# Turning the attention's exponentials with 8 full-array transposes instead of 16 half-height ones

## The chip, the cores and the metric

One core of one Trainium2 chip runs the whole program. The metric is the device time of one execution in microseconds. The kernel before takes 3098.49 us (median of three runs, 3095.78 to 3099.0).

## The reference

Eight images of 512 channels and 32 x 32 pixels pass through two layers, each with a residual and a group normalisation ahead of it. Layer 0 is full self-attention over the 1024 pixels with 8 heads of 64. Layer 1 is a deformable attention in windows of 8 x 8 pixels. The change touches layer 0 alone:

```
def _L0_conv_ref(x, Wqkv, bqkv, Wout, bout):      # x: (8, 512, 32, 32)
    xs = x.reshape(b, c, seq).transpose(0, 2, 1)   # seq = 1024
    qkv = xs @ Wqkv + bqkv
    q, k, v = heads(...)                           # (b, 8, 1024, 64)
    scores = einsum('bhqd,bhkd->bhqk', q, k) / sqrt(64)
    attn = softmax(scores, axis=-1)
    out = einsum('bhqk,bhkd->bhqd', attn, v)
    out = out.transpose(0, 2, 1, 3).reshape(b, seq, c) @ Wout + bout

x = x + L0(group_norm(x))
x = x + L1(group_norm(x))                          # deformable window attention with an MLP bias
```

Everything is computed in fp32. Products that need the full precision are split into a high and a low half and multiplied three times.

## The kernel before

The program is written by hand for each engine: PE (TensorE), ACT (ScalarE), DVE (VectorE), POOL and the DMA queues run their own lists of instructions, and semaphores tie them together. The order of each list is that of the code.

For each of the eight images the attention runs in 32 steps (`STEPS`). Step n handles one pair of heads (n // 8) and one block of 128 queries (n % 8). In a step and for each head h of the pair:

- `scores` (L629) makes the scores of 128 queries against 1024 keys in one of two double banks of PSUM: six matmuls per head with 64 contraction rows. The two heads lie on the two halves of the array's rows.
- DVE takes the negated row maximum (`neg_max`, L1389). ACT writes the exponentials to SBUF in `exps` (`PB`, L1069), queries on the partitions and keys along the row.
- `turn` (L649) transposes these exponentials on PE, so that the keys lie on the partitions. It writes to the double bank `TB` (PSUM banks 4 and 5), the only one for both heads.
- `copy_turned` brings `TB` to SBUF (`exps_turned`, `PT`): ACT for head 0 (L1079), DVE for head 1 (L1398). PE may write `TB` again only when this copy is done (`t_free`).
- `value_product` (L664) multiplies `exps_turned` by the values, once for two steps.

PE's list in step n is: scores of step n+1, turn of head 0, a filler, turn of head 1. The filler is a `piece` (L689) of the projection of the next pair's queries and keys (n = 0 and the odd n up to 21), both halves of a value product (even n from 2 to 20) or one half of it (from n = 22 on). From n = 22 on smaller blocks of layer 1 of the image before are mixed in, and DVE normalises the next image.

The array can be used as a whole (128 rows by 128 columns) or in parts. A row of the profile names the shape ahead of the operand: 64*128 for scores and turns, 128*64 for value products, 128*128 for pieces and all other transposes. One turn before is 16 transposes: for each of 8 blocks of 128 keys one for the queries 0 to 63 and one for 64 to 127, each written to its own bank of `TB`.

## Time and profile before

| | before |
|---|---|
| median of three runs | 3098.49 us |
| the profiled execution | 3095.78 us |
| its span (first to last instruction) | 3094.0 us |
| PE busy | 2826.2 us (91%) |
| DVE busy | 2207.2 us (71%) |
| ACT busy | 1657.7 us (54%) |
| mean granted PE clock | 0.966 of full speed |

The page of the profile gives busy times by engine, the span in 40 slices, the chain of work that ended last and the costliest groups of instructions. PE's busy time counts overlapping matmuls once; the end of a matmul in these records is modelled, so the distance from one start to the next is the better measure of what PE spends. In the timeline, instructions of one line that follow each other are merged into one row with their count.

### The profile page before, as it was taken

How to read it: one execution, taken by the hardware profiler on the slowest of the kernel's cores; microseconds unless marked ns; L12 is line 12 of the kernel's file. 1: busy time of each engine (PE TensorE's matmuls, PEld its weight loads, DVE VectorE, ACT ScalarE, POOL GpSimd, SP SyncE). 2: the span in 40 equal slices, each digit the busy share in tenths (PEclk: the TensorE clock that was granted, in tenths of full speed). 3: DMA queues.
4: the chain of work that ended last, by engine and by line, in shares of the span. 5: the costliest groups of instructions: out<-in, count | busy, mean ns of one | idle time of the engine just before them, and what ended most of it. 6: DMA issues, size and time to landing. Idle time of an engine off the chain costs nothing.

```text
span 3094.0 us, 59663 instructions
## 1 busy us (share of the span) xinstructions
PE 2826.2 (91%) x24696; PEld 1964.6 (63%) x24696; DVE 2207.2 (71%) x2934; ACT 1657.7 (54%) x2429; POOL 197.0 (6%) x157
## 2 busy tenths in 40 slices
PE   6999799999999999899999999999998999998858
PEld 5666576756766577665776667665676756765434
DVE  5666677687775787767867777668777587775746
ACT  2563465374663755535654556536465375663624
POOL 0000020000200002000020001100020000200200
PEclk9999899999999999999999999999999999998968
DMA  5123013311134011340123211332113311104040
GB/s 196 51 59 110 28 33 90 116 58 52 37 80 165 6 54 37 102 145 28 37 62 119 93 42 32 64 123 79 44 38 86 121 51 52 37 12 169 14 105 28
DMA packets 141534, 221.10 MB, mean 71 GB/s; under 512 B 77713, under 2 KB 96660, under 8 KB 137396
## 3 DMA queue, kind: packets, MB, share of 16 engines
q1 hardware_dynamic: 136596, 190.03, 19.8%
q10 hardware_dynamic: 4672, 27.26, 3.6%
q8 instruction: 199, 3.26, 0.7%
q14 instruction: 67, 0.55, 0.1%
HBM read 162.40 MB, written 54.84 MB: 70 GB/s over the span
## 4 chain that ended last, share of the span: by engine, by line
PE 71%; DVE 16%; issue 4%; DMA 3%; ACT 3%; SPq 1%; another core or an unknown queue 0%; ACTq 0%; DVEq 0%; POOL 0%
PE banks L673 12%; PE banks L613 10%; PE banks L642 9%; PE banks L660 8%; PE banks L603 6%; PE banks L852 5%; PE banks L715 4%; PE banks L862 3%; DVE neg_max L1389 3%; PE banks L853 3%; PE banks L854 3%; DVE exps_turned L1398 3%; DMA point_outputs_dram<-point_outputs 2%; PE banks L825 2%; DVE qk_halves L1567 1%
## 5 line engine op out<-in xcount | busy, mean ns | idle before, releaser
L1389 DVE TENSOR_REDUCE neg_max<-banks 128x1 f32<-128x1024 f32 x512 | 601.4, 1216 | 91.1 <-PE banks L642 90.3
L1069 ACT ACTIVATE exps<-banks,neg_max 128x1024 f32<-128x1024 f32 x512 | 566.6, 1113 | 46.7 <-DVE neg_max L1389 46.5
L1079 ACT ACTIVATE exps_turned<-banks 128x1024 f32<-128x1024 f32 x256 | 262.3, 1025 | 579.8 <-PE banks L660 569.4
L1398 DVE COPY exps_turned<-banks 128x1024 f32<-128x1024 f32 x256 | 313.1, 1223 | 324.7 <-PE banks L660 310.5
L642 PE MATMUL banks<-qk_halves 64*128 64x512 f32 x3072 | 440.3, 418 | 72.1 <-ACT exps L1069 49.2
L673 PE MATMUL banks<-exps_turned,values 128*64 128x256 f32 x4096 | 480.0, 384 | 0.8 <-issue 0.8
L660 PEld LDWEIGHTS banks<-ident,exps 64*128 64x128 f32 x8192 | 312.1, 140 | 215.4 <-issue 190.1
L660 PE MATMUL banks<-ident,exps 64*128 64x64 f32 x8192 | 367.4, 229 | 43.8 <-DVE exps_turned L1398 38.7
L642 PEld LDWEIGHTS banks<-qk_halves 64*128 64x128 f32 x3072 | 296.9, 192 | 124.4 <-issue 88.7
L673 PEld LDWEIGHTS banks<-exps_turned,values 128*64 128x64 f32 x4096 | 279.7, 137 | 138.3 <-issue 4.0
L1567 DVE SCALAR_TENSOR_TENSOR qk_halves<-banks,qk_halves 128x1024 fp32r<-128x1024 f32 x256 | 301.6, 1217 | 85.6 <-ACT qk_halves L1118 85.4
L613 PE MATMUL banks<-x_hi,wqk_ring 128*128 128x512 f32 x992 | 340.0, 406 | 0.0
L1118 ACT ACTIVATE qk_halves<-banks 128x1024 fp32r<-128x1024 f32 x256 | 249.2, 1023 | 147.5 <-PE banks L833 128.2
L852 PE MATMUL banks<-qk_halves,mlp_w_hi 128*128 128x512 f32 x512 | 233.1, 455 | 28.4 <-ACT exps L1134 21.6
L613 PEld LDWEIGHTS banks<-x_hi,wqk_ring 128*128 128x128 f32 x992 | 188.5, 190 | 44.5
L1583 DVE TENSOR_SCALAR exps<-banks,mlp_b 128x512 f32<-128x512 f32 x256 | 189.9, 745 | 31.9 <-PE banks L854 24.8
L852 PEld LDWEIGHTS banks<-qk_halves,mlp_w_hi 128*128 128x128 f32 x512 | 98.3, 192 | 177.3 <-ACT exps L1134 125.6
L853 PE MATMUL banks<-qk_halves,mlp_w_hi 128*128 128x512 f32 x512 | 205.2, 401 | 0.0
L854 PE MATMUL banks<-qk_halves,mlp_w_lo 128*128 128x512 f32 x512 | 204.3, 399 | 0.0
L613 PE MATMUL banks<-x_lo,wqk_ring 128*128 128x512 f32 x496 | 195.5, 394 | 0.0
L715 PE MATMUL banks<-wv_halves,x_hi 128*128 128x512 f32 x512 | 168.8, 411 | 18.4 <-DVE x_lo L1360 18.4
L1134 ACT ACTIVATE exps<-banks,mlp_b 128x512 f32<-128x512 f32 x256 | 168.4, 693 | 28.9 <-PE banks L854 28.4
(181 smaller groups left out, 3344.2 us busy)
## 6 DMA issues: line engine op xcount, KB each, us to landing
wqk_ring<-wqk_split SPq DMA_DIRECT2D x62, 512.0 KB, 4.3
wo_halves<-wo_split_dram SPq DMA_DIRECT2D x8, 2048.0 KB, 7.6
exps_turned<-in_x SPq DMA_DIRECT2D x32, 512.0 KB, 5.5
x_dram<-exps SPq DMA_DIRECT2D x32, 512.0 KB, 2.6
exps_turned<-x_dram SPq DMA_DIRECT2D x32, 512.0 KB, 6.2
out<-exps_turned SPq DMA_DIRECT2D x32, 512.0 KB, 2.8
recips_b<-recips_dram SPq DMA_DIRECT2D x240, 64.0 KB, 3.5
x_image<-in_x ACTq DMA_DIRECT2D x14, 1024.0 KB, 14.2
```

The source lines that it names most:

```text
L613: mm = pe.matmul(dst, weights[:, a, k], half[:, k, c:c + 512], start=(k == 0 and a == 0 and half is XH), stop=(k == CT - 1 and a == 1))
L642: mm = pe.matmul(slot(("s", 2 * n + h, i))[:, 512 * c:512 * c + 512], QK[rows, p % 2, a, P * j:P * j + P], QK[rows, p % 2, b, 512 * c:512 ...
L660: mm = pe.transpose(TB[:, r, kt * D:kt * D + D], PB[rows, 2 * h + n % 2, kt * P:(kt + 1) * P], IDENT[rows, rows])
L673: mm = pe.matmul(OB[D * h:D * h + D, 0:256], V[:, kt, hc:hc + D], PT[:, u % 2, h, kt], start=(kt == 0), stop=(kt == KT - 1))
L715: mm = pe.matmul(slot(("v", n, i))[:, 512 * s:512 * s + 512], half[:, k, P * tt:P * tt + P], WV[:, a, k], start=(k == 0 and half is XH and ...
L852: pe.matmul(h2_bank(c), W2H[:], h1_hi_half(u)[:, cols], start=True, stop=False)
L853: pe.matmul(h2_bank(c), W2H[:], h1_lo_half(u)[:, cols], start=False, stop=False)
L854: pe.matmul(h2_bank(c), W2L[:], h1_hi_half(u)[:, cols], start=False, stop=True)\
L1069: freed(act.activation(PB[:, 2 * h + n % 2], slot(("s", m, i)), ACT.Exp, bias=NM[:, m:m + 1], accum_out=SS[:, m:m + 1]), ("s", m, i))
L1389: dve.tensor_reduce(NM[:, m:m + 1], slot(("s", m, i)), AX.X, ALU.max, negate=True).then_inc(mx, 1)
L1398: dve.tensor_copy(PT[:, n // 2 % 2, 1, :, P * j:P * j + P].rearrange("p k (r q) -> p k r q", r=2), TB.rearrange("p r (k q) -> p k r q", k= ...
L1567: freed(dve.scalar_tensor_tensor(out=h1_lo_half(u), in0=slot(("h1", u, j)), scalar=0.0, in1=h1_hi_half(u).bitcast(F32), op0=ALU.max, op1=A ...
```

## The change

`turn` issues one transpose per block of 128 keys over all 128 queries, 8 in all, each 128 x 128 with the whole identity as the moving operand. Blocks 0 to 3 go to bank 4 and blocks 4 to 7 to bank 5. The two copies read `TB` accordingly; what they write to `exps_turned` is the same data at the same places, in runs of 128 elements instead of 64.

```diff
                 for kt in range(KT):
-                    for r in range(2):
-                        rows = slice(D * r, D * r + D)
-                        mm = pe.transpose(TB[:, r, kt * D:kt * D + D],
-                                          PB[rows, 2 * h + n % 2, kt * P:(kt + 1) * P], IDENT[rows, rows])
+                    mm = pe.transpose(TB[:, kt // 4, kt % 4 * P:kt % 4 * P + P],
+                                      PB[:, 2 * h + n % 2, kt * P:(kt + 1) * P], IDENT[:])
                 mm.then_inc(t_full, 1)
...
-                act.activation(PT[:, n // 2 % 2, 0, :, P * j:P * j + P].rearrange("p k (r q) -> p k r q", r=2),
-                               TB.rearrange("p r (k q) -> p k r q", k=KT), ACT.Copy).then_inc(t_free[0], 1)
+                act.activation(PT[:, n // 2 % 2, 0, :, P * j:P * j + P],
+                               TB.rearrange("p s (k q) -> p (s k) q", k=4), ACT.Copy).then_inc(t_free[0], 1)
...
-                dve.tensor_copy(PT[:, n // 2 % 2, 1, :, P * j:P * j + P].rearrange("p k (r q) -> p k r q", r=2),
-                                TB.rearrange("p r (k q) -> p k r q", k=KT)).then_inc(t_free[1], 1)
+                dve.tensor_copy(PT[:, n // 2 % 2, 1, :, P * j:P * j + P],
+                                TB.rearrange("p s (k q) -> p (s k) q", k=4)).then_inc(t_free[1], 1)
```

On PE nothing changes its place; a turn is a row of 8 where it was one of 16. Steps 1 and 2 of image 0 before, from the turn of head 1 (`exps` turned through `ident`, L660), over the scores (L642), to the value product (L673):

```order
L660 MATMUL banks<-ident,exps 128x64 x16
L642 MATMUL banks<-qk_halves 128x512 x12
L660 MATMUL banks<-ident,exps 128x64 x16
L673 MATMUL banks<-exps_turned,values 64x256 x16
L660 MATMUL banks<-ident,exps 128x64 x16
L642 MATMUL banks<-qk_halves 128x512 x12
```

The same place after the change:

```order
L658 MATMUL banks<-ident,exps 128x128 x8
L642 MATMUL banks<-qk_halves 128x512 x12
L658 MATMUL banks<-ident,exps 128x128 x8
L671 MATMUL banks<-exps_turned,values 64x256 x16
L658 MATMUL banks<-ident,exps 128x128 x8
L642 MATMUL banks<-qk_halves 128x512 x12
```

The neighbours of each turn are the ones it had.

## Rows read from the trace of the kernel before

**Rows 1.** The page: PE's busy time; the granted clock in 40 slices, in tenths.

```profile
PE 2826.2 (91%) x24696; PEld 1964.6 (63%) x24696; DVE 2207.2 (71%) x2934; ACT 1657.7 (54%) x2429; POOL 197.0 (6%) x157
...
PEclk9999899999999999999999999999999999998968
```

**Rows 2.** The page: the chain that ended last, by line, share of the span.

```profile
PE banks L673 12%; PE banks L613 10%; PE banks L642 9%; PE banks L660 8%; PE banks L603 6%; PE banks L852 5%; PE banks L715 4%; PE banks L862 3%; DVE neg_max L1389 3%; PE banks L853 3%; PE banks L854 3%; DVE exps_turned L1398 3%; DMA point_outputs_dram<-point_outputs 2%; PE banks L825 2%; DVE qk_halves L1567 1%
```

**Rows 3.** Stretches of image 3: length; busy PE, PEld, DVE, ACT, POOL; clock; DMA.

```profile
1106.00:1242.00 136.00, 134.21 (x1442) 98.51 (x1438) 103.00 (x125) 88.27 (x139) 20.48 (x16) 0.99 0.16 35
1242.00:1310.00 68.00, 59.61 (x768) 43.04 (x766) 53.57 (x87) 38.25 (x60) 1.02 (x1) 1.00 0.34 81
```

**Rows 4.** Timeline of two steps of image 3: start, length in us, engine, line.

```profile
1163.12 0.71 PE L660 MATMUL banks<-ident,exps 64*128 64x64 f32 x16
...
1166.39 0.39 PE L613 MATMUL banks<-x_hi,wqk_ring 128*128 128x512 f32 x1
...
1166.70 0.71 PE L660 MATMUL banks<-ident,exps 64*128 64x64 f32 x16
...
1167.23 1.64 PE L642 MATMUL banks<-qk_halves 64*128 64x512 f32 x12
...
1168.83 0.71 PE L660 MATMUL banks<-ident,exps 64*128 64x64 f32 x16
...
1169.47 3.67 PE L673 MATMUL banks<-exps_turned,values 128*64 128x256 f32 x32
...
1173.08 0.71 PE L660 MATMUL banks<-ident,exps 64*128 64x64 f32 x16
...
1173.60 1.64 PE L642 MATMUL banks<-qk_halves 64*128 64x512 f32 x12
1173.83 1.22 DVE L1398 COPY exps_turned<-banks 128x1024 f32<-128x1024 f32 x1 [2.04 <-PE banks L660]
...
1175.20 0.71 PE L660 MATMUL banks<-ident,exps 64*128 64x64 f32 x16
```

**Rows 5.** Groups by form: count, busy us, mean ns of one, idle before.

```profile
L660 PE MATMUL banks<-ident,exps 64*128 64x64 f32 x8192 | 367.4, 229 | 43.8 <-DVE exps_turned L1398 38.7 <-ACT exps_turned L1079 4.3 <-issue 0.2
...
L1398 DVE COPY exps_turned<-banks 128x1024 f32<-128x1024 f32 x256 | 313.1, 1223 | 324.7 <-PE banks L660 310.5 <-remote 11.6 <-issue 0.5
...
L817 PE MATMUL banks<-ident,pixels 128*128 128x128 f32 x256 | 34.8, 290 | 9.7 <-DVE qk_halves L1373 6.2 <-ACT normed L1272 3.6
...
L1437 DVE COPY pixels<-banks 128x1024 f32<-128x1024 f32 x14 | 17.1, 1224 | 1.0 <-PE banks L806 0.2
```

**Rows 6.** Timeline of three places with full-array transposes.

```profile
1263.84 0.66 PE L751 MATMUL banks<-ident,pixel_weights 128*128 128x128 f32 x4
1264.43 0.71 PE L660 MATMUL banks<-ident,exps 64*128 64x64 f32 x16
...
1437.18 0.39 PE L854 MATMUL banks<-qk_halves,mlp_w_lo 128*128 128x512 f32 x1
...
1437.42 1.03 PE L817 MATMUL banks<-ident,pixels 128*128 128x128 f32 x8
...
1450.20 0.38 PE L907 MATMUL banks<-ident,probabilities 128*128 128x128 f32 x2
1450.34 0.48 PE L613 MATMUL banks<-x_hi,wqk_ring 128*128 128x512 f32 x1
```

**Rows 7.** Timeline of PE in image 3's steps 23 to 31, idle time in brackets.

```profile
1246.75 1.66 PE L642 MATMUL banks<-qk_halves 64*128 64x512 f32 x12 [1.18 <-issue]
1248.22 0.69 PE L660 MATMUL banks<-ident,exps 64*128 64x64 f32 x16
...
1261.32 0.71 PE L660 MATMUL banks<-ident,exps 64*128 64x64 f32 x16 [1.16 <-DVE exps_turned L1398]
...
1300.84 0.73 PE L715 MATMUL banks<-wv_halves,x_hi 128*128 128x512 f32 x2 [1.20 <-DVE x_lo L1360]
```

**Rows 8.** Timeline of DVE there.

```profile
1264.53 0.73 DVE L1536 COPY sampled<-banks 64x64 f32<-64x64 f32 x4 [1.10 <-PE banks L751]
```

## Prediction

> **What bounds the kernel now.** I read the page's busy shares first: TensorE (PE) is busy 91% of the 3094.0 us span, and the granted clock is 8 to 9 tenths in all 40 slices [rows 1]. The chain of waits comes next: its first four lines are PE's in the attention (L673 value products, L613 projections, L642 scores, L660 the turns) with 12 + 10 + 9 + 8 = 39% of the span, and L660 alone holds 8% [rows 2]. So PE time around L660 is the thing to price, and the question is in how many places PE is really the one that everything waits for.
>
> The table by stretches answers that for image 3. From the first turn to that of step 22 (1106 to 1242 us) PE is busy 134.21 of 136.00 us. From there to the last turn (1242 to 1310) it is busy 59.61 of 68.00, and DVE 53.57 [rows 3]. The first 22 of an image's 32 steps are bound by PE, the last ten only in part.
>
> The timeline shows one step of each kind [rows 4]. Step n is: scores of step n+1, turn of head 0, filler, turn of head 1. The filler is a piece of the next projection (12 of the 22 steps: n = 0 and the odd ones) or a value product (the even n from 2 to 20, 10 steps). From turn to turn of head 0 the piece step takes 1168.83 - 1163.12 = 5.71 us and the product step 1175.20 - 1168.83 = 6.37 us. A turn's start lies 0.64 us before the next operation where that has another array shape (1168.83 to 1169.47) and 0.52 us where scores follow, which are 64 rows by 128 columns as the turn is (1173.08 to 1173.60). Scores to turn takes 1.60 us.
>
> **The turn itself.** Before, 16 transposes of 64 x 128 stand in 0.71 us. One lasts 0.23 [rows 5], so their starts are (0.71 - 0.23)/15 = 32 ns apart on average: one on the upper and one on the lower half of the rows each 64 ns, the two side by side. Now there are 8 of 128 x 128. The trace holds this very form elsewhere: eight of L817 take 1.03 us, two of L907 0.38, four of L751 0.66 [rows 6]. Six more cost 1.03 - 0.38 = 0.65, so the starts are 0.109 us apart and the last one lasts 0.27; L751, which comes straight after another array shape, has 0.66 - 0.27 - 3 x 0.109 = 0.06 more before its second. So the starts of a turn will spread over 7 x 0.109 = 0.76 us (0.82 after a change of shape) in place of 0.48. Half as many instructions, but each streams twice the columns, and nothing runs beside it any more.
>
> **The edges.** A full-array operation that follows a full-array one costs little: L907's two transposes start 0.14 us before the projection behind them, that is 0.109 and then 0.03 [rows 6]. Leaving full shape for another: L751's four start 0.59 us before the L660 behind them, that is 0.06 + 3 x 0.109 + 0.20 [rows 6]. Entering from L613 costs 1166.70 - 1166.39 = 0.31 us when the turn is half-height [rows 4], and 1437.42 - 1437.18 = 0.24 us (L854 to L817) when both are full [rows 6]. What the trace does not have is scores (half-height) followed by a full-height turn. The nearest rows: 0.31 for a change of shape behind 512 columns, and from 1246.75 to 1248.22, where nothing else held the turn, 1.47 us for scores to turn in the same shape [rows 7]. The starts of the scores spread over 1.64 - 0.39 = 1.25, so I take 1.25 + 0.31 = 1.56 us, with ends 1.47 and 1.75 (another 0.2, what leaving the full shape costs).
>
> The Trainium skill, page "TensorEngine Tiling (Array Packing)", section "Key Properties", says that a change of tiling mode drains TensorE. The 0.31 against 0.24 above and the 0.20 against 0.03 agree with it. By that rule the edges from the scores into the first turn and from the second turn into the scores are new drains in every step, and a piece step loses the two around its piece.
>
> **Sum for the first 22 steps.** Product step: turn 0 from 0.64 to 0.59 + 4 x 0.109 = 1.03, +0.39; turn 1 from 0.52 to 1.03, since scores now have another shape, +0.51; scores to turn 1.60 to 1.56, -0.04; together +0.86. Piece step: turn 0 from 0.64 to 0.82 + 0.03 = 0.85, +0.21; piece to turn 1 from 0.31 to 0.24, -0.07; turn 1 from 0.52 to 0.76 + 0.20 = 0.96, +0.44; -0.04; together +0.54. Per image 10 x 0.86 + 12 x 0.54 = 15.1 us.
>
> Is 1.60 us a PE time at all? DVE's copy of the turned tile starts 0.75 us after its turn, takes 1.22 and lets the next turn go 0.15 later (1173.08, 1173.83, 1175.20 [rows 4]): today this loop of 2.12 us decides. With the longer turn it becomes 0.75 + 0.28 + 0.05 + 1.22 + 0.15 = 2.45 us (0.05 for the longer last transpose), against 0.96 + 1.56 = 2.52 on PE. PE decides by 0.07, so nothing is hidden there. Some of the image's waits will be swallowed, though: the steps without waits would make 12 x 5.71 + 10 x 6.37 = 132.2 us, and 136.0 are measured [rows 3], so 3.8 us are waits for others. I take 1.5 of them off (between 0 and 3.8): 13.6 us.
>
> **The last ten steps.** They carry half a product each and wait for DVE or ACT. I went through them with this price. Step 22: its second turn ends before a wait of 1.18 us [rows 7], +0.1. Step 23: scores, turn 0, ACT's copy, ACT's exps and the next scores hang together without slack, +0.5. Step 24: DVE works without a break until the turn at 1261.32, which waited 1.16 us for it [rows 7], 0. Steps 25, 26, 29: DVE stands idle for a small transposed block that sits behind turn 0 and half a product (1.10 us at 1264.53, [rows 8]), so turn 0 counts and turn 1 does not, +0.39 each. Steps 27 and 28: both turns less a wait of 0.4 and 0.2, +0.5 and +0.4. Step 30: the values of the next image wait 1.20 us for DVE's x_lo [rows 7], 0. Step 31: +0.65, as PE is full after it. Together 3.3 us (ends: 1.5, only the certain ones, and 8, all ten at 0.8).
>
> **The copies.** ACT and DVE read and write the same 1024 elements, now in runs of 128 instead of 64. DVE's present copy takes 1223 ns and a copy of a plain 128 x 1024 tile, L1437, 1224 [rows 5]. Runs of 64 cost nothing now, so longer runs give nothing: 0 (between -1 and +1 us in all).
>
> **Total.** (13.6 + 3.3) x 8 images = 135 us on the profiled execution's 3095.8 us: 3231 us. That execution is the fastest of three, 2.7 us under their median, so against the median of 3098.5 it is +4.3%. The bounds: (15.1 - 3.8 + 1.5) x 8 = 102 gives 3198, (15.1 + 8) x 8 = 185 gives 3281.
>
> **Rivals.**
> - *Most of it is hidden.* DVE and ACT bind more of the steps than the chain shows, and waits take the added PE time. For it: DVE is busy 103.00 of 136.00 us there and one DVE wait is already what starts a turn. Against it: PE's 134.21 of 136.00. If only half the steps of the first part pay: 8 x (7.5 + 1.5) = 72, 3168 us.
> - *Faster.* TensorE is paced there by its instructions, of which a turn has half as many. If a full transpose took the 32 ns that a half one takes now, a turn would shrink by 8 x 0.032 = 0.26 us; two turns -0.52; against it the new edges of a product step (+0.05 + 0.17 - 0.04 = +0.18) and of a piece step (-0.12 - 0.07 + 0.17 - 0.04 = -0.06). Per image 10 x -0.34 + 12 x -0.58 = -10.4 us, 8 images -83: 3013 us. It decides from a spacing below about 50 ns. Against it stands 109 ns in L817 and L751 with operands of the same type and size. The Trainium skill, page "TensorEngine Tiling (Array Packing)", section "Instruction Overhead", gives about 60 cycles of overhead per matmul; by it the old turn of 16 pays twice what the new one does, the direction of this rival. The same section's sentence also has one column cost as much as 60, which would leave 64 columns at their own length and the rival without its gain.
> - *The edges cost more, or the clock falls.* With 1.75 us for scores to turn, 8 x 32 x 0.19 = 49 us come on top: 3280. If the granted clock fell to 0.95 in the attention, about 200 us an image, it would be another 80: 3310. Against it: it is 0.99 and 1.00 in both stretches [rows 3] and PE gets fewer pauses.
> - *The change does not do what it says*, and the transposes are split in two again: no change. The order of instructions shows 8 for 16.
>
> **Chances.** Forecast case (3190 to 3285 us) 0.82; mostly hidden 0.08; dearer 0.05; faster 0.04; no change 0.01. The predicted time is 3231 us. The range 3185 to 3285 us holds the first with both bounds. A measurement tells 0.2% here, some 6 us: faster 0.04, within 0.01, slower 0.95.
>
> **What would show it.** In the changed profile: 4096 transposes in place of 8192, eight of them in about 1.03 to 1.09 us; product steps of 7.2 us and piece steps of 6.25 us in the middle of an image; scores to turn 1.56 us with no idle before the turn; an image's attention longer by 17 us (13.6 in the first part, 3.3 in the second); DVE's copy at 1223 ns. I would be wrong if the spacing came out under 109 ns, if the first part's steps stayed near 5.7 and 6.4 us, or if the turn still waited for DVE's copy in most steps.

## The result and the profile after

The changed kernel takes 3207.42 us (median of four runs, 3202.72 to 3211.99); the kernel before, run beside it, 3098.74 (3095.78 to 3107.9). The ratio is 1.035 [1.032, 1.037]. The change makes the program 109 us slower; 3231 us was forecast, with 3185 to 3285 as the range.

The page of the profile after, in the order busy times, granted clock, chain by line:

```profile
PE 3000.6 (94%) x20600; PEld 2107.4 (66%) x20600; DVE 2205.4 (69%) x2934; ACT 1656.9 (52%) x2429; POOL 196.1 (6%) x157
...
PEclk9999899999999999999999999999999999998968
...
PE banks L658 14%; PE banks L671 13%; PE banks L642 12%; PE banks L613 11%; PE banks L603 5%; PE banks L850 4%; PE banks L713 4%; PE banks L860 3%; PE banks L851 3%; PE banks L852 3%; DMA point_outputs_dram<-point_outputs 3%; PE banks L823 2%; SPq L474 2%; DVE qk_halves L1565 1%; DVE neg_max L1387 1%
```

The turn, now L658, is the first line of the chain with 14% of 3208.6 us, about 450 us. It was fourth with 8% of 3094.0, about 250 us [rows 2]. PE is busy 94% of the span in place of 91, with 4096 instructions fewer [rows 1]. The 40 slices of the clock are the same.

Groups by form (count, busy, mean ns of one, idle before):

```profile
L658 PE MATMUL banks<-ident,exps 128*128 128x128 f32 x4096 | 559.3, 280 | 15.4 <-DVE exps_turned L1396 14.6
...
L1396 DVE COPY exps_turned<-banks 128x1024 f32<-128x1024 f32 x256 | 313.5, 1225 | 425.0 <-PE banks L658 422.0 <-issue 1.3
```

The turn's busy time went from 367.4 to 559.3 us and its idle time from 43.8 to 15.4 [rows 5]. DVE's copy takes 1225 ns, 1223 before.

Image 3 again, cut at the same two places as [rows 3], the first turn and that of step 22:

```profile
1149.68:1299.23 149.55, 149.40 (x1090) 111.73 (x1088) 103.23 (x126) 88.01 (x139) 20.29 (x16) 0.99 0.12 31
1299.23:1370.76 71.53, 67.10 (x600) 49.08 (x598) 53.06 (x85) 38.04 (x60) 1.02 (x1) 0.98 0.29 77
```

The first stretch grew from 136.0 to 149.55 us, and PE now pauses for 0.15 us in it where it had paused for 1.8. The same work of DVE (103 us) lies beside a longer one. The timeline of two steps (start, length in us) is the counterpart of [rows 4]:

```profile
1218.27 1.09 PE L658 MATMUL banks<-ident,exps 128*128 128x128 f32 x8
1219.30 3.67 PE L671 MATMUL banks<-exps_turned,values 128*64 128x256 f32 x32
1222.90 1.09 PE L658 MATMUL banks<-ident,exps 128*128 128x128 f32 x8
1223.92 1.66 PE L642 MATMUL banks<-qk_halves 64*128 64x512 f32 x12
1225.51 1.09 PE L658 MATMUL banks<-ident,exps 128*128 128x128 f32 x8
1226.36 0.48 PE L613 MATMUL banks<-x_hi,wqk_ring 128*128 128x512 f32 x1
...
1228.97 0.39 PE L613 MATMUL banks<-x_hi,wqk_ring 128*128 128x512 f32 x1
1229.20 1.03 PE L658 MATMUL banks<-ident,exps 128*128 128x128 f32 x8
1230.17 1.67 PE L642 MATMUL banks<-qk_halves 64*128 64x512 f32 x12
1231.77 0.33 PE L658 MATMUL banks<-ident,exps 128*128 128x128 f32 x1
```

A product step is 1225.51 - 1218.27 = 7.24 us (6.37 before), a piece step 1231.77 - 1225.51 = 6.26 (5.71 before). From a turn to a product it is 1.03, to a piece 0.85, from a piece to a turn 0.23, from a turn to scores 1.02 and 0.97, from scores to a turn 1.59 and 1.60. (The last row is cut off by the end of the stretch shown.)

Where the 114.6 us between the two profiled spans lie, added up over the eight images from the starts of the turns (the start of the program, ahead of the first turn, has the 0.2 us that are missing):

| part of an image, sum of 8 | before | after | difference | forecast |
|---|---|---|---|---|
| first 22 steps | 1101.8 | 1193.7 | +91.9 | +109 |
| last ten steps | 531.7 | 549.5 | +17.8 | +26 |
| between the attentions and behind the last | 1391.3 | 1396.0 | +4.7 | 0 |

### The profile page after: what moved, and what is told of

Its sections match the earlier page's. It is cut to its first block, busy times and chain, and to the rows that moved or that the text cites. A ratio compares the mean times of both kernels' runs of the same rounds, so it can differ in the third digit from the quotient of the medians.

```text
span 3208.6 us, 51471 instructions
## 1 busy us (share of the span) xinstructions
PE 3000.6 (94%) x20600; PEld 2107.4 (66%) x20600; DVE 2205.4 (69%) x2934; ACT 1656.9 (52%) x2429; POOL 196.1 (6%) x157
## 4 chain that ended last, share of the span: by engine, by line
PE 80%; DVE 9%; DMA 4%; ACT 2%; issue 2%; SPq 2%; DVEq 0%; POOL 0%; ACTq 0%
PE banks L658 14%; PE banks L671 13%; PE banks L642 12%; PE banks L613 11%; PE banks L603 5%; PE banks L850 4%; PE banks L713 4%; PE banks L860 3%; PE banks L851 3%; PE banks L852 3%; DMA point_outputs_dram<-point_outputs 3%; PE banks L823 2%; SPq L474 2%; DVE qk_halves L1565 1%; DVE neg_max L1387 1%
## 5 line engine op out<-in xcount | busy, mean ns | idle before, releaser
L1077 ACT ACTIVATE exps_turned<-banks 128x1024 f32<-128x1024 f32 x256 | 262.7, 1026 | 714.4 <-PE banks L658 714.4
L1396 DVE COPY exps_turned<-banks 128x1024 f32<-128x1024 f32 x256 | 313.5, 1225 | 425.0 <-PE banks L658 422.0
L658 PE MATMUL banks<-ident,exps 128*128 128x128 f32 x4096 | 559.3, 280 | 15.4 <-DVE exps_turned L1396 14.6
L658 PEld LDWEIGHTS banks<-ident,exps 128*128 128x128 f32 x4096 | 455.0, 142 | 174.5 <-issue 135.7
L642 PE MATMUL banks<-qk_halves 64*128 64x512 f32 x3072 | 439.8, 419 | 53.3 <-ACT exps L1067 39.6
L642 PEld LDWEIGHTS banks<-qk_halves 64*128 64x128 f32 x3072 | 287.3, 190 | 138.2 <-issue 98.5
L850 PE MATMUL banks<-qk_halves,mlp_w_hi 128*128 128x512 f32 x512 | 235.2, 459 | 31.0 <-ACT exps L1132 24.9
```

The source lines that it names most:

```text
L642: mm = pe.matmul(slot(("s", 2 * n + h, i))[:, 512 * c:512 * c + 512], QK[rows, p % 2, a, P * j:P * j + P], QK[rows, p % 2, b, 512 * c:512 ...
L658: mm = pe.transpose(TB[:, kt // 4, kt % 4 * P:kt % 4 * P + P], PB[:, 2 * h + n % 2, kt * P:(kt + 1) * P], IDENT[:])
L850: pe.matmul(h2_bank(c), W2H[:], h1_hi_half(u)[:, cols], start=True, stop=False)
L1396: dve.tensor_copy(PT[:, n // 2 % 2, 1, :, P * j:P * j + P], TB.rearrange("p s (k q) -> p (s k) q", k=4)).then_inc(t_free[1], 1)
```

## The experiments

Twelve experiments were made in three groups, each group on another chip and with runs of the kernel before beside it. The kernel before took 3122.14 us in the first group (3114 to 3135, 12 runs), 3123.49 in the second (3110 to 3133, 16 runs) and 3112.09 in the third (3106 to 3117, 7 runs), against 3098.74 beside the changed kernel. The ratios below are always with the kernel before of the same group. "Steps" are the medians from turn 0 to turn 0 over steps 8 to 20 of all images, product and piece; "first part" is the sum of the first 22 steps over eight images, as in the table above.

| kernel | us | ratio | steps | turn 1 to next turn 0 | first part |
|---|---|---|---|---|---|
| before | 3098.7 | | 6.37, 5.71 | 2.13 | 1101.8 |
| after | 3207.4 | 1.035 [1.032, 1.037] | 7.24, 6.26 | 2.61 | 1193.7 |
| serial_halves | 3210.6 | 1.027 [1.024, 1.031] | 6.94, 6.30 | 2.42 | 1188.3 |
| head0_full | 3170.6 | 1.015 [1.012, 1.018] | 6.75, 6.05 | 2.27 | 1155.1 |
| head1_full | 3138.6 | 1.005 [1.003, 1.007] | 6.75, 5.95 | 2.51 | 1136.0 |
| act_copies | 3101.3 | 0.993 [0.991, 0.995] | 6.25, 5.60 | 2.02 | 1120.0 |
| before_again | 3124.2 | 1.001 [0.999, 1.003] | 6.37, 5.72 | 2.13 | 1124.1 |
| after_again | 3214.6 | 1.029 [1.026, 1.033] | 7.24, 6.26 | 2.61 | 1193.3 |
| head0_again | 3172.2 | 1.016 [1.013, 1.019] | 6.75, 6.05 | 2.24 | 1152.6 |
| head1_again | 3138.7 | 1.005 [1.003, 1.007] | 6.75, 5.94 | 2.51 | 1137.7 |
| extra_waits | 3452.8 | 1.110 [1.108, 1.111] | 8.27, 7.33 | 2.72 | 1366.4 |
| before_waits | 3362.3 | 1.081 [1.079, 1.083] | 7.53, 6.98 | 3.20 | 1295.1 |
| split_copy | 3067.6 | 0.986 [0.984, 0.988] | 6.20, 5.54 | 2.00 | 1080.1 |
| act_copies_again | 3085.8 | 0.992 [0.990, 0.995] | 6.25, 5.60 | 2.02 | 1099.2 |

### One half after the other

The kernel before, with its 16 half-height transposes in another order: all eight of the upper half of the rows first, then the eight of the lower half.

```diff
-                for kt in range(KT):
-                    for r in range(2):
+                for r in range(2):
+                    for kt in range(KT):
```

> The kernel before with the same 16 half-height transposes per turn, but first the eight of queries 0 to 63 and then the eight of 64 to 127, so that neighbours use the same half of the array and no two run side by side. Shape, drains and copies stay as before. Theory A (my prediction's reading: a transpose costs what its moving columns stream, 128 columns 0.109 us, and pairs of 64 ran side by side): a half-height one alone takes about 0.055 us, a turn's starts spread over 15 x 0.055 = 0.83 us instead of 0.48, +0.35 per turn, PE-bound steps +0.7, about +15 us an image, 3098.7 to about 3200 us, ratio 1.03. Theory B (the load of 128 columns of weights sets the 0.109 us, whatever streams): 0.109 each, 1.64 us a turn, +1.16 per turn, ratio 1.15 to 1.2. Theory C (issue of instructions sets 32 ns each): nothing changes, ratio 1.00.

Measured: 3210.55 us, near theory A and far from B and C. The starts of a turn spread over 0.76 to 0.79 us in place of 0.49, and the steps grew by 0.57 and 0.58 us. By the medians of the single intervals, the starts within one half lie 62 ns apart, and three pairs in the middle, where one half follows the other, only 5 to 7 ns; the average over the 15 intervals is 51 to 53. In the kernel before (turns of head 1) a pair starts within 3 ns and the next pair 59 later, so a pair takes the same 62 ns as one transpose alone. That is why 16 small transposes fit into 0.49 us: two neighbours in the list use different rows of the array at the same time. A whole one takes 109. The full-array form gives up this pairing and gets nothing for it but fewer instructions.

Two things are not taken apart. Each half of the rows also writes its own bank of PSUM, so rows and banks change together here; the full-array turn changes its bank after the fourth transpose and keeps its 109 ns there. And a half-height transpose has half the columns to stream and half the rows to load, so the run does not tell which of the two makes it 62 ns instead of 109. The plain full-array matmuls of L761, which stream only 64 columns, also start 111 to 112 ns apart; so 64 columns alone do not make an operation short.

Of the 0.57 us of a step, turn 0 has 0.27. The other 0.30 lies between turn 1 and the next turn 0 (2.42 in place of 2.13), where DVE's copy can only start when the longer turn 1 is over. The edge between turn and scores is cheaper here, as both are half-height:

```profile
1226.97 0.83 PE L660 MATMUL banks<-ident,exps 64*128 64x64 f32 x13
1227.58 0.50 PE L642 MATMUL banks<-qk_halves 64*128 64x512 f32 x1
1227.63 0.35 PE L660 MATMUL banks<-ident,exps 64*128 64x64 f32 x3
```

These rows of the timeline of serial_halves show it: the first of the scores starts before the last three transposes.

### The change for one head alone

head0_full and head1_full take the new `turn` and the new copy for one head and leave the other's as they were.

```diff
                 for kt in range(KT):
-                    for r in range(2):
+                    if h == 0:                  # h == 1 in head1_full
+                        mm = pe.transpose(TB[:, kt // 4, kt % 4 * P:kt % 4 * P + P], ...)
+                    else:
+                        for r in range(2):
...
```

> Only head 0's turns are made with 8 full-height transposes (with ACT's copy in the new layout); head 1's stay half-height. If spacing and edges are as read from the changed kernel's trace (109 ns; 0.31 into the turn from the scores, 0.20 out to another shape, 0.03 out to a full shape): product step +0.39, piece step +0.21, and scores to turn still decided by DVE's copy (2.12 us from turn 1 to turn 0, PE would need 0.52 + 1.56 = 2.08). 10 x 0.39 + 12 x 0.21 = 6.4 us an image, less about 1.5 of swallowed waits, plus about 2 in the last ten steps: +55 us, 3154, ratio 1.018. Rival (the drains at the scores are what costs): the first turn bears only one of the two new drains, and costs half of the change's 109 us whatever its filler, with product and piece steps alike.

> Only head 1's turns are made with 8 full-height transposes (with DVE's copy in the new layout). From turn 1 to the next turn 0 DVE's copy then takes 0.75 + 0.28 + 0.05 + 1.22 + 0.15 = 2.45 us against 0.96 + 1.47 = 2.43 to 2.49 us on PE (scores to a half-height turn in the same shape), so 2.12 becomes about 2.46: product step +0.34, piece step +0.34 - 0.07 = +0.27. 10 x 0.34 + 12 x 0.27 = 6.6 us an image, less up to 3 of swallowed waits, plus about 1 in the last ten steps: +40 us, 3139, ratio 1.013. If instead turn 1 costs what its own length and drain add (+0.51 a step): ratio 1.028. The two single runs should add up to the whole change (1.035) within a few us if no effect needs both.

Measured: head 0 alone +0.38 in a product step and +0.34 in a piece step, head 1 alone +0.37 and +0.24, both together +0.87 and +0.54. The prices of the edges hold. The piece step of head0_full was to grow by 0.21 only. That the two steps grew nearly alike, and the time by about half of the change's, is what the rival of this run had forecast. The timeline of head0_full shows another cause, PE first and then ACT:

```profile
1203.56 1.06 PE L659 MATMUL banks<-ident,exps 128*128 128x128 f32 x8
...
1207.32 0.71 PE L665 MATMUL banks<-ident,exps 64*128 64x64 f32 x16
1208.02 1.66 PE L642 MATMUL banks<-qk_halves 64*128 64x512 f32 x12
```

```profile
1204.66 1.03 ACT L1084 ACTIVATE exps_turned<-banks 128x1024 f32<-128x1024 f32 x1 [2.72 <-PE banks L659]
1205.59 1.11 ACT L1074 ACTIVATE exps<-banks,neg_max 128x1024 f32<-128x1024 f32 x1
...
1206.67 1.12 ACT L1074 ACTIVATE exps<-banks,neg_max 128x1024 f32<-128x1024 f32 x1
1207.67 0.21 ACT L1074 ACTIVATION_READ_ACCUMULATOR exps<-banks,neg_max 128x1 f32 x1
```

Turn, copy, two exponentials, and only then are the scores' banks free: 1208.02 - 1203.56 = 4.46 us. The scores follow their turn 0.70 us after its start, not 0.52. The longer turn of head 0 moves the copy on ACT, and that moves the scores. The medians agree: in the product step turn 0 alone has the +0.38 and the scores follow turn 1 after 0.52 as before, and in the piece step turn 0 has +0.18, within 0.03 of its forecast, and the scores +0.19. With both turns long the same distance is 1230.17 - 1225.51 = 4.66 us on PE itself, so after does not feel this loop.

The sum of the parts is 48 + 16 = 65 us above the kernel before of their own group, where after had been 109 us above its own. Forecast were 55 and 40. Against that quieter kernel before (3098.7) they would be 72 + 40 = 112. So either the two halves of the change help each other to do harm, or the kernel before had become slower by 20 us and the slow kernels had not. That is what the second group asks.

### Each of them again

after_again, before_again, head0_again and head1_again are the same four programs run beside each other.

> The changed kernel once more, since the kernel before took 3122 us beside the last four runs and 3099 beside the first of the changed one. Theory A (the 3099 to 3122 come from single slow transfers and starts, which stretch single steps of the kernel before by 1 to 4 us; the changed kernel's steps are longer than these delays reach and swallow them): the changed kernel stays at 3205 to 3215 us whatever the one before takes, and if that is 3120 the ratio falls to 1.028. Theory B (the chip or the day is slower as a whole): both move, ratio 1.033 to 1.037 again.

> The kernel before, unchanged, as its own control and for a second trace. Ratio 1.000 within 0.3%. Its steps in an image's first 22: medians 6.37 and 5.71 us again, with single steps of 7 to 10 us at other places than in the first trace (theory A), or all steps longer by 0.7% (theory B).

> Full-height turns for head 0 alone, beside the whole change and head 1 alone on one chip. If the parts add up: this plus head1_again equals after_again, each against the kernel before, within 10 us. In the steps of the traces they do: product step +0.38 and +0.37 against +0.87, piece step +0.34 and +0.24 against +0.54. Expected 3160 to 3172 us.

> Full-height turns for head 1 alone. Expected 3132 to 3142 us, and the sum of both parts as said for head0_again.

Measured: 3214.60, 3124.24, 3172.22 and 3138.67. The second explanation is the right one: all three changed programs stay within 7 us of what they took before, and the original is 25 us longer than in the first measurement. Its typical steps are the same to 10 ns. It is single steps that grew: of the 33.7 us between the two profiled spans 22.3 lie in the first parts. The other 11 lie mainly between and behind the attentions and are not explained. Of the 104 steps 8 to 20, the first trace of before has 6 that are more than 1 us over the median of their kind, before_again has 11, and both traces of after have none. Timeline of PE, DVE and ACT in one such step of before_again:

```profile
1923.42 3.67 PE L673 MATMUL banks<-exps_turned,values 128*64 128x256 f32 x32
1927.03 0.71 PE L660 MATMUL banks<-ident,exps 64*128 64x64 f32 x16
1927.55 1.64 PE L642 MATMUL banks<-qk_halves 64*128 64x512 f32 x12
1931.95 0.72 PE L660 MATMUL banks<-ident,exps 64*128 64x64 f32 x16 [2.76 <-DVE exps_turned L1398]
1932.60 0.79 PE L613 MATMUL banks<-x_hi,wqk_ring 128*128 128x512 f32 x1
...
1930.58 1.22 DVE L1398 COPY exps_turned<-banks 128x1024 f32<-128x1024 f32 x1 [4.83 <-remote]
...
1929.14 0.38 ACT L1172 ACTIVATE attended<-banks 128x256 f32<-128x256 f32 x1 [2.35 <-remote]
```

PE's turn was over at 1927.03 + 0.71 = 1927.74, its product at 1923.42 + 3.67 = 1927.09. DVE starts on the first 2.8 us later and ACT on the second 2.0 us later, each with nothing else to do. "remote" means that the trace names no instruction whose end let them go. PE then waits for DVE, and the pieces behind the pause have the clock's lower level as well (granted clock 0.50 to 0.51 from 1932.6 to 1936): 0.79 us for one at 1932.60 that takes 0.48 in after. The group of DVE's copy shows the sum of it, in before_again and then, as [rows 5] had it, 11.6 us in four places in the first trace:

```profile
L1398 DVE COPY exps_turned<-banks 128x1024 f32<-128x1024 f32 x256 | 313.1, 1223 | 346.8 <-PE banks L660 308.8 <-remote 36.0
```

The kernels with longer steps show none or few such late starts, and after's first part is the same in both traces (1193.7 and 1193.3) where before's grew from 1101.8 to 1124.1. So most of what separates the ratio 1.035 from 1.029 is the kernel before, which was quiet in the first measurement. Whether the chip makes the difference or the hour is open, as each group had another chip.

The parts still do not add up: 48.7 + 15.2 = 64 us against 91 for the whole in the same group, where a gap of at most 10 was forecast. The typical steps explain about 7 of the 27. The gap is that of the first parts in these four traces: +28.5 and +13.6 against +69.2. The reading that fits is that each part alone, with 1 stretched step of 104, already swallows the late starts of before, so the sum of the parts takes that gain twice and the whole takes it once. No run tests it by itself.

### More instructions, same work

A late signal of PE might come from PE's own stream of instructions. The page has their transfers as a queue of their own, 16 KB a packet. Packets, MB and share for before and then for after:

```profile
q8 instruction: 199, 3.26, 0.7%
```

```profile
q8 instruction: 167, 2.74, 0.6%
```

After has 8192 instructions fewer (59663 to 51471 on the pages), and 32 x 256 = 8192: a packet is 256 instructions. The Trainium skill, page "Runtime: NRT & Kernel Launch", section "Instruction fetch mechanics", says the same (blocks of 16 KiB, 256 instructions) and that crossing into a new block is mostly hidden. The size agrees with the packets here; no run here prices a crossing by itself. extra_waits is after with waits that are long fulfilled, so many that it is again as long as before; before_waits is before with still more. Their rows have 199 and 223 packets.

```diff
                 for kt in range(KT):
+                    for _ in range(4):
+                        if h:
+                            pe.wait_ge(t_free[0], i * STEPS + n + 1)
+                        elif i * STEPS + n:
+                            pe.wait_ge(t_free[1], i * STEPS + n)
                     mm = pe.transpose(TB[:, kt // 4, kt % 4 * P:kt % 4 * P + P],
```

```diff
                         for h in range(2):
                             rows = slice(D * h, D * h + D)
+                            for _ in range(4):
+                                if i * STEPS + n > 2:
+                                    pe.wait_ge(t_free[0], i * STEPS + n - 1)
                             mm = pe.matmul(slot(("s", 2 * n + h, i))[:, 512 * c:512 * c + 512],
```

> The changed kernel with four waits on a semaphore value that has long been reached ahead of each of the eight transposes of a turn. What is asked is why the kernel before has single steps stretched by 1 to 4 us, in which VectorE and ScalarE start late, and the changed kernel hardly any. Theory A, the sequencer's supply of instructions: the stretched steps depend on how many instructions are fetched per us. Then they come back: steps 8 to 20 of an image show again 5 or more steps over 1 us above the median of their kind, the sum of the first 22 steps of all images rises from 1193 us by 8 to 25 us on top of anything the waits cost by themselves, and the time is 3222 to 3240 us. Theory B, slack: the changed kernel's longer steps hide late starts whatever the instructions are; the steps stay at 7.24 and 6.25 us with at most one stretched step, 3207 to 3218 us. If two more instructions do not fit beside a transpose of 109 ns, the spread of a turn's starts rises above 0.82 us in every turn; that price is read from the spread and taken off first.

> The kernel before with four such waits ahead of each of the twelve matmuls of the scores: two more instructions each, 24 per step, 6072 in all, 223 packets of instructions in place of 199. Theory A (supply of instructions): more stretched steps than the kernel before has; the sum over the first 22 steps of each image rises from 1102 to 1124 us (two traces of it) to 1135 us or more, the time to 3135 to 3180 us, ratio 1.005 to 1.02. Theory B: the count of instructions does not matter; sum 1100 to 1125 us, ratio 0.998 to 1.002. A lengthening of the scores' own spread of 1.25 us would be a price of the waits themselves and is taken off first.

Measured: 3452.78 and 3362.33 us, far outside of what either theory gave, as the waits have a price of their own. Timeline of extra_waits:

```profile
1314.14 1.03 PE L663 MATMUL banks<-ident,exps 128*128 128x128 f32 x8
1315.11 1.65 PE L642 MATMUL banks<-qk_halves 64*128 64x512 f32 x12
1316.80 2.14 PE L663 MATMUL banks<-ident,exps 128*128 128x128 f32 x8
1318.87 3.67 PE L676 MATMUL banks<-exps_turned,values 128*64 128x256 f32 x32
```

Head 0's turn takes 2.14 in place of 1.09 us, head 1's 1.03 as ever. The median spread of starts is 1.685 us for head 0, 0.24 per transpose, and still 0.819 for head 1. Both have as many waits. The reading: head 0's turn begins with a wait for DVE's copy, and only when that is over can PE's sequencer go through the others, so it can't be ahead of the array. Head 1's were gone through while the long filler streamed. In before_waits the twelve scores of one step take 3.06 us instead of 1.64, again (3.06 - 0.39)/11 = 0.24 us each.

The price taken off first, as written: the steps of extra_waits are 1.03 and 1.07 us longer than after's, about 1.05 x 256 = 269 us, more than the 242 us between 3452.8 and the mean of after's two times. So nothing is left for stretched steps, and none of steps 8 to 20 is stretched. The same in before_waits: no step of the 104, and 7.6 us of "remote" idle time of DVE in three places. With its longer steps it runs through instructions at the rate of before (about 312 in two steps of 14.5 us, 264 in 12.1). Theory A, by the count or rate alone, has fallen; theory B stands in so far as longer steps suffice. But both kernels also gave DVE and ACT 1 us more of slack per step, so a part of the fetches in the late signals isn't excluded, only their number as the rule.

### Shorter copies

act_copies gives head 1's copy to ACT in place of DVE, behind its exponentials. split_copy has DVE copy the half of bank 4 and ACT that of bank 5. In both, ACT's splitting of the next image in steps 27 and 28 moves behind the new copy. The diff shows the copies of split_copy:

```diff
-                dve.tensor_copy(PT[:, n // 2 % 2, 1, :, P * j:P * j + P].rearrange("p k (r q) -> p k r q", r=2),
-                                TB.rearrange("p r (k q) -> p k r q", k=KT)).then_inc(t_free[1], 1)
+                dve.tensor_copy(PT[:, n // 2 % 2, 1, :, P * j:P * j + D],
+                                TB[:, 0].rearrange("p (k q) -> p k q", k=KT)).then_inc(t_free[1], 1)
...
+            def copy_turned_half(n, i):
+                act.wait_ge(t_full, i * TILES + 2 * n + 2)
+                j = n % 2
+                act.activation(PT[:, n // 2 % 2, 1, :, P * j + D:P * j + P],
+                               TB[:, 1].rearrange("p (k q) -> p k q", k=KT), ACT.Copy).then_inc(t_free2, 1)
```

> The kernel before (half-height turns), but ACT instead of DVE also copies head 1's turned tile (1.03 us instead of 1.22), after its exponentials. Theory (before, DVE's copy gates every first turn, by 0.13 us beyond PE's own 1.99): turn 1 to turn 0 goes from 2.12 to 1.99, -0.13 in 22 steps, the waits for DVE in the first part (1 to 4.7 us an image) mostly vanish, and the last ten steps, where DVE works without a break, lose up to 6 us an image: together about -10 us an image, 3015 us, ratio 0.973. Rival: ACT is the next bound; its exponentials come later behind the extra copy, and the scores wait for them: 1 us in ten steps of each image, ratio 1.00 to 1.02.

> The same program as act_copies (head 1's tile copied by ScalarE in place of VectorE), to learn which of its features repeat. If its gain is one of the loop, steps of 6.25 and 5.60 us and a ratio of 0.991 to 0.996 come again. If the stretched steps belong to places in the program, as in the two traces of the kernel before, at least half of those that act_copies had (images 1 to 6) come at the same image and step; if they are chance, the places differ and the sum of the first 22 steps may lie anywhere from 1080 to 1130 us.

> The kernel before, with the copy of head 1's turned tile split: VectorE copies the half of bank 4, ScalarE that of bank 5. Theory A: the loop turn 1, copy, next turn 0 (2.12 us) binds the kernel before, and with half a copy (about 0.65 us in place of 1.22) TensorE's own 1.99 to 2.02 us takes its place as it did with the whole copy on ScalarE, so steps of 6.25 and 5.60 us in place of 6.37 and 5.72; 22 steps times 0.13 us times 8 images are 23 us, less what stretched steps take back: ratio 0.990 to 0.996. Theory B: a copy on two engines costs each its fixed part and ScalarE comes to its half late behind its exponentials, so the loop does not get shorter: turn 1 to turn 0 2.1 us or more, ratio 0.999 to 1.01.

Measured: 3101.29 (0.993), 3085.84 (0.992) and 3067.57 us (0.986 [0.984, 0.988]), the fastest program of the study, 45 us below the kernel before. The 3015 us forecast for act_copies did not come. Its steps became 0.13 and 0.11 us shorter as expected, but the last ten steps gave 9 us in all instead of up to 48, and the late starts did not vanish. split_copy is below its range (0.990 to 0.996). Its timeline:

```profile
1163.71 0.67 PE L662 MATMUL banks<-ident,exps 64*128 64x64 f32 x16
1164.31 3.67 PE L676 MATMUL banks<-exps_turned,values 128*64 128x256 f32 x32
1167.92 0.71 PE L662 MATMUL banks<-ident,exps 64*128 64x64 f32 x16
1168.44 1.63 PE L643 MATMUL banks<-qk_halves 64*128 64x512 f32 x12
1169.91 0.47 PE L662 MATMUL banks<-ident,exps 64*128 64x64 f32 x10
...
1168.67 0.69 DVE L1408 COPY exps_turned<-banks 128x512 f32<-128x512 f32 x1 [2.21 <-PE banks L662]
...
1168.67 0.60 ACT L1088 ACTIVATE exps_turned<-banks 128x512 f32<-128x512 f32 x1 [0.25 <-PE banks L662]
```

The two half copies run side by side, 0.69 and 0.60 us in place of 1.22, and are done 0.5 us before PE starts the next turn. Scores to turn is 1.47 us, PE's own time, not 1.60. This confirms the reading that DVE's copy decides the start of turn 0 in the kernel before: freed of it, the steps are 6.20 and 5.54 us. By the steps alone that is about 0.17 x 176 = 30 us, and 3112 to 3068 is 45. The rest was not taken apart; the last ten steps are 16 us shorter than before's in the profiled executions.

The stretched steps are there again: act_copies has 15 of 104, its second run 8, and 6 of these 8 are at the same image and step as in the first, where 15 of 104 places would give 1 by chance. (Forecast was that at least half of the first run's 12 in images 1 to 6 come again; 5 did.) The traces before and before_again share two (step 10 of image 1, step 8 of image 5). So they belong in part to places in the program, and how many come and how long they are changes from one execution to the next. A kernel with shorter steps shows more of them, one with longer steps fewer: 8 in split_copy, 5 in serial_halves, 4 and 1 in the two of head 0, 1 and 1 in those of head 1, none in after.

## Why the prediction held, and where its terms were off

**The spacing.** Forecast 0.109 us from start to start with 0.06 more after a change of shape, measured 108 to 109 ns and 164 to 167 for the first interval after a change of shape. The spread is 0.82, and 0.76 behind a piece. The rival "faster" wanted less than 0.05.

**The edges.** Forecast turn to product 1.03, measured 1.03. Turn to piece 0.85 and 0.85. Piece to turn 0.24 and 0.23. Turn to scores 1.03 and 0.96, measured 1.02 and 0.97. Scores to turn, the one place where no row of the trace had the form, forecast 1.56 with ends 1.47 and 1.75, measured 1.59 and 1.60: above the value taken, by 0.03 to 0.04, well inside. The last of the scores starts 0.31 to 0.33 us before the turn. The rule of the Trainium skill, page "TensorEngine Tiling (Array Packing)", section "Key Properties", that a change of tiling mode drains TensorE, has its price here: 0.31 to 0.33 into the turn against 0.23 where both are full, 0.20 out of it against 0.03.

**The steps.** Forecast 6.37 + 0.86 = 7.23 and 5.71 + 0.54 = 6.25; medians 7.24 and 6.26.

**Who decides.** Forecast PE with 2.52 us from turn 1 to turn 0 over DVE's loop with 2.45, so nothing hidden. Measured 2.61, and the idle time before the turn for DVE fell from 38.7 to 14.6 us [rows 5]. Right: DVE's copy ends 2.36 us after the start of turn 1 (median) and would let the next turn go at about 2.5, so PE decides by about 0.1.

**The waits swallowed: mis-sized.** The step "I take 1.5 of them off (between 0 and 3.8)" gave +13.6 us an image. Image 3 had +13.3 (136.3 to 149.6 between the exact starts of the turns), but the mean of the eight is 91.9 / 8 = 11.5. Of 15.1 us on PE, 3.6 were swallowed. The waits had been read from image 3 alone, which had fewer than most: by the steps without waits (132.2 us) the eight images of before had 5.5 us each (1101.8 / 8 = 137.7), up to 8.6 in image 0 and 7.6 in image 5, where single steps were stretched. In after the eight images lie between 148.2 and 149.8 us. By its own steps (12 x 6.26 + 10 x 7.24 = 147.5) the mean of 149.2 leaves 1.7 us of waits: of 5.5 us about two thirds vanish in the kernel whose PE is longer. That the low end of the term (15.1 - 3.8 = 11.3) comes close is luck, as its 3.8 stood for all waits of one image.

**The last ten steps: mis-sized, through step 22.** Forecast +3.3 an image, measured 17.8 / 8 = +2.2. Image 3 by steps:

| step | 22 | 23 | 24 | 25 | 26 | 27 | 28 | 29 | 30 | 31 |
|---|---|---|---|---|---|---|---|---|---|---|
| forecast | 0.1 | 0.5 | 0 | 0.39 | 0.39 | 0.5 | 0.4 | 0.39 | 0 | 0.65 |
| measured | 0.16 | 0.54 | -0.14 | 0.35 | 1.37 | 0.83 | 0.30 | 0.35 | -0.07 | 0.65 |

Eight of ten agree within 0.15 us. Step 26 is off by a cause that the forecast had only as a rival for the whole attention, the clock. Stretches of after, step 26 in two halves, image 3 and then image 4:

```profile
1326.17:1333.01 6.84, 5.77 (x46) 4.44 (x46) 5.20 (x16) 3.22 (x5) 0.00 (x0) 1.00 0.70 271
1333.01:1339.05 6.04, 6.04 (x37) 4.08 (x36) 5.61 (x11) 1.77 (x2) 1.02 (x1) 0.72 0.24 16
1713.09:1719.90 6.81, 5.74 (x46) 4.43 (x46) 5.17 (x16) 3.22 (x5) 0.00 (x0) 1.00 0.71 275
1719.90:1724.43 4.53, 4.53 (x38) 3.00 (x38) 4.38 (x9) 1.77 (x2) 1.02 (x1) 1.00 0.10 2
```

The first halves are alike, with the same pause of 1.07 us for DVE's channel_stats. Behind it the granted clock is 0.72 on the mean in image 3, in part at its lower level, and 1.00 in image 4, and the same scores, turn, half product and filler need 6.04 against 4.53 us:

```profile
1332.69 0.39 PE L699 MATMUL banks<-channel_stats,group_average 128*128 128x8 f32 x2 [1.07 <-DVE channel_stats L1343]
1333.01 2.59 PE L642 MATMUL banks<-qk_halves 64*128 64x512 f32 x12
1335.53 1.72 PE L658 MATMUL banks<-ident,exps 128*128 128x128 f32 x8
```

The starts of the twelve scores behind that pause tell it for all images: they spread over 1.26 to 1.29 us at the full clock and over 1.70 to 2.30 where it fell. It fell in two of the six images 1 to 6 of before (1 and 4), in four of before_again, in four of after and in five of after_again. At the full clock step 26 takes 7.99 us in before and 8.44 in after, and +0.45 is near the 0.39 of the forecast; the rest of the +1.37 of image 3 is a fall that before happened to miss there. Over images 1 to 6 the falls add 3.2 us in after and 2.2 in before, so they move the sum by 1 us only. Whether the change makes it more frequent (9 of 12 against 6 of 12) can't be told from so few.

What moves the sum is step 22. In images 5 and 6 of before it took 9.37 and 9.84 us in place of 5.87, and 6.04 and 6.03 in after; that alone is -7.1 us in the sum. before_again has one such step (8.74 us), the two traces of after none, so that may be chance of the execution; without it the last ten steps would give 24.9 us against 26. ACT's issue of the next image's loads is what lasted there, 3.16 us, with head 0's copy behind it on the same engine and the turn behind the copy (before, image 5; the row of image 4 stands last for comparison):

```profile
1982.96 3.16 ACTq L1189 DMA_DIRECT2D x_image<-in_x  x2
1986.22 1.02 ACT L1079 ACTIVATE exps_turned<-banks 128x1024 f32<-128x1024 f32 x1 [4.54 <-issue]
...
1987.39 0.71 PE L660 MATMUL banks<-ident,exps 64*128 64x64 f32 x16 [1.94 <-ACT exps_turned L1079]
...
1611.76 0.90 ACTq L1189 DMA_DIRECT2D x_image<-in_x  x2
```

**The copies.** Forecast nothing; 1225 and 1026 ns against 1223 and 1025.

**The sum.** 135 us forecast, 114.6 measured between the spans (3208.6 - 3094.0): 17 us of the difference from the swallowed waits, 9 from the last ten steps, and 4.7 the other way between and behind the attentions, where the forecast had none. Direction, cause and the typical step times of the first part are as forecast. Two terms were too large, both because one image was taken for all eight.

**A reading of the page.** The prediction says that the granted clock is 8 to 9 tenths in all 40 slices. The 39th has 6 [rows 1]. Nothing in the sum rests on it, as the attention's stretches were read by themselves (0.99 and 1.00 [rows 3]).

## What to carry to other kernels

Count a TensorE edit by the distance between starts and by what runs side by side: 16 half-height transposes in pairs cost 0.49 us, 16 with one half after the other 0.76 to 0.79, 8 of the full array 0.82, and each change of the array's shape another 0.1 us on the way into a turn and 0.17 on the way out of a full one. Read the waits that a longer step will swallow from all repetitions of the stretch, not from one; here two thirds of them went. Where an engine's short copy alone lets the next use of a bank start, splitting it over two engines was worth more here (1.4%) than anything done to the transposes.

## What the runs showed of the hardware beyond that

A wait on a semaphore value that has long been reached is not free on TensorE when the sequencer isn't ahead. Two more instructions per transpose raised the distance of starts from 0.109 to 0.24 us in head 0's turns, which begin with a real wait. If the sequencer alone sets the 0.24, one costs at most (0.241 - 0.032)/2 = 0.10 us, an estimate with the old turn's 0.032 us per transpose and its load; it is at least (0.241 - 0.109)/2 = 0.07. Behind a long filler (head 1) the same waits cost nothing: the spread stays at 0.819 us.

In kernels with short steps DVE and ACT started up to 2.8 us after the end of the PE work that they waited for, with nothing else to do in between, in part at the same places of the program in several executions. The number of instructions fetched, put up by 8176 and by 6072, did not bring or multiply them. What makes them late remains open.

After one and the same pause of 1.07 us, in the same code, the granted clock stayed at 1.00 in two images of after and fell in four.
